# Last tile's guide scores with tokens on partitions, final window product in fp32, and re-ordered set-up work

**Profile.** One profiled execution on the slowest core, in us unless ns is written; L12 is line 12 of the kernel. 1 busy time (PEld: TensorE's weight loads), 2 busy tenths in 40 slices (PEclk: granted clock), 3 DMA queues, 4 the chain that ended last, 5 costly groups with the idle time before them and its releaser, 6 DMA issues.

```text
span 666.6 us, 21939 instructions
## 1 busy us (share of the span) xinstructions
PE 526.2 (79%) x7161; PEld 403.2 (60%) x7161; DVE 542.3 (81%) x3180; ACT 485.0 (73%) x3653; POOL 300.1 (45%) x533
## 2 busy tenths in 40 slices
PE   4677788888888888887888888888888888888762
PEld 2556566666666666665666666666666666666541
DVE  6556888888888888888888888888888888887787
ACT  2677777777777777877777787777777777777731
POOL 2433444544444454444445444444544444444332
PEclk9999999999999999996555555555555555555555
DMA  7000000000000000000000000000000000000000
GB/s 208 3 2 6 6 7 11 9 10 10 11 5 7 11 10 9 11 9 6 6 9 11 10 10 9 10 3 11 9 10 10 11 9 3 10 10 10 10 1 12
DMA packets 15319, 8.94 MB, mean 13 GB/s; under 512 B 1314, under 2 KB 15076, under 8 KB 15204
## 3 DMA queue, kind: packets, MB, share of 16 engines
q1 hardware_dynamic: 14532, 7.02, 3.8%
q10 hardware_dynamic: 672, 0.52, 0.3%
HBM read 3.48 MB, written 2.10 MB: 8 GB/s over the span
## 4 chain that ended last, share of the span: by engine, by line
PE 59%; ACT 32%; issue 4%; DVE 3%; POOL 1%; DMA 0%; POOLq 0%; DVEq 0%
PE U L1034 15%; PE ZP L1038 13%; ACT guess L437 10%; PE DN L1034 8%; PE Z L1034 7%; ACT HF L426 7%; ACT h_near L427 6%; PE TA L1034 5%; PE TA L1135 5%; PE Z L1038 3%; PE DN L1135 2%; PE ZP L1034 1%; ACT xn_hi L442 1%; ACT post_a_hi L442 1%; ACT pre_a_hi L442 1%
## 5 line engine op out<-in xcount | busy, mean ns | idle before, releaser
L1034 PEld LDWEIGHTS Z<-guess,wh_parts 128*128 128x128 bf16 x3069 | 161.2, 105 | 215.5 <-issue 175.0
L437 ACT ACTIVATE guess<-ZP 128x4 f16<-128x4 f32 x1023 | 177.4, 173 | 134.0 <-PE ZP L1038 132.3
L1038 PE MATMUL ZP<-h_near,wh_low 128*128 128x4 f16 x1023 | 167.8, 164 | 109.4 <-ACT h_near L427 104.6
L530 DVE TENSOR_TENSOR h_lo<-HF,guess 128x4 f16<-128x4 f32 x1024 | 165.8, 162 | 100.6 <-ACT HF L426 80.2
L1034 PE MATMUL Z<-guess,wh_parts 128*128 128x4 f16 x3069 | 226.3, 167 | 0.0
L427 ACT ACTIVATE h_near<-Z 128x4 f16<-128x4 f32 x1024 | 172.9, 169 | 0.0
L1038 PE MATMUL Z<-h_lo,wh_low 128*128 128x4 f16 x1023 | 167.8, 164 | 0.0
L426 ACT ACTIVATE HF<-Z 128x4 f32<-128x4 f32 x1024 | 161.8, 158 | 0.1
L1061 PEld LDWEIGHTS <-wh_low 128*128 128x128 f16 x1023 | 141.1, 138 | 7.9
L1073 PEld LDWEIGHTS <-wh_low 128*128 128x128 f16 x1023 | 106.5, 104 | 0.0
L343 POOL TENSOR_TENSOR n_r<-n_mv,p_mhalf 128x1 f32<-128x1 f32 x64 | 35.2, 550 | 69.0 <-DVE n_mv L549 69.0
(11 more groups left out here) (263 smaller groups left out, 1330.4 us busy)
## 6 DMA issues: line engine op xcount, KB each, us to landing
result<-X SPq DMA_DIRECT2D x32, 64.0 KB, 1.5
emb_before<-emb SPq DMA_DIRECT2D x30, 62.0 KB
X<-x SPq DMA_DIRECT2D x3, 512.0 KB, 6.9
emb_before<-emb SPq DMA_DIRECT2D x30, 2.0 KB
X<-x SPq DMA_DIRECT2D x1, 448.0 KB, 4.1
w<-w_up_t ACTq DMA_DIRECT2D x1, 256.0 KB, 3.2
w<-w_down_t ACTq DMA_DIRECT2D x1, 256.0 KB, 3.9
wmats<-window_mats SPq DMA_DIRECT2D x1, 192.0 KB, 4.2
```

The source lines that it names most:

```text
L437: nc.scalar.activation(guess[par][:, cols], (Z[par] if first else ZP)[:, cols], ACT.Tanh).then_inc(guess_ready, 1)
L530: nc.vector.tensor_tensor(h_lo[par][:, cols], HF[:, cols], guess[par][:, cols], ALU.subtract).then_inc(hlo_ready, 1)
L1034: return nc.tensor.matmul(dst, stationary, moving, start=start, stop=stop, skip_group_check=True)
L1038: return nc.tensor.add_instruction(mybir.InstMatmult(name=nc.get_next_instruction_name(), start_tensor_calc=start, stop_tensor_calc=stop, ...
```

**Starting point.**

| what | value |
|---|---|
| median of 3 runs | 668.33 us (668.32 to 668.40) |
| profiled execution | 668.43 us, span 666.6 us |
| PE busy | 526.2 us (79%) |
| DVE (VectorE) busy | 542.3 us (81%) |
| ACT (ScalarE) busy | 485.0 us (73%) |
| POOL (GpSimd) busy | 300.1 us (45%) |
| chain that ended last | PE 59%, ACT 32%, issue 4%, DVE 3%, POOL 1% |
| first input copy of the recurrence (PE ZP L1034) | starts at 17.00 us |
| the same of the second tile | starts at 36.46 us |
| load of the up weights | 256 KB on ScalarE's queue, 3.2 us from issue to landing |

**Computes.**

```python
def ternary_linear(x, w):                     # weights to -1, 0, 1
    alpha = mean(abs(w))
    w_q = sign(w) * (abs(w) > 0.5 * alpha)
    return (x / (rms(x) + 1e-8)) @ w_q.T
x = x + 0.5 * ffn(layernorm(x))               # "pre": up, gelu, down, ternary weights
x = x + rnn(layernorm(x))                     # h = tanh(xt + h @ Wh.T + b), 1024 steps
x = x + 0.5 * ffn(layernorm(x))               # "post"
x = x + 0.5 * (layernorm(layernorm(x)) * g + b)   # the routed attention has cap = 4 // 16 = 0 tokens
e = layernorm(x)
d = e[t+1] - e[t]                             # differences of neighbouring tokens
n, m = d / |d|, tanh(2 * |d|)
s = softmax(2 * cos(n, guides))               # 64 guides
blend = 0.6 * n + 0.4 * s @ guides
x = x + sum_over_last_8(weight * m * blend) / sum_over_last_8(weight * m)
x = x + 0.5 * (layernorm(layernorm(x)) * g + b)
```

**Change tried.**

- In the head, the loads of both weight matrices are issued on SyncE's queue, behind the first tile, instead of on ScalarE's. ScalarE makes the absolute values of the up weights with their sum, and their signs; VectorE then makes each half of the ternary up weights in one operation from those two. The first part of the split of the recurrent weights is placed ahead of the square sum.
- In the first three tiles the set-up of the 64 directions, the waits for constants and the shift matrices are placed in other turns, and fp32 copies of those vectors and of one window matrix are kept.
- The last tile's difference is also made transposed. Its scores are one fp32 product of it with the 64 vectors, with tokens on partitions and 64 columns wide; the division by the magnitude is the scale of the tanh. The exponentials are 64 wide, their sum comes with them, and they are transposed for the product with their values.
- The last tile's window product is one fp32 product added to two fp16 products of the tile before, in a bank of its own.
- In the drain the stages of the last two tiles have other keys.

```diff
-            third_last_end = {1: 1, 3: 6.1, 4: 9.1, 5: 9.15, 6: 9.2, 7: 9.3, 8: 36.25, 9: 36.3, 10: 36.4}
+            third_last_end = {1: 1, 3: 6.1, 4: 9.1, 5: 9.15, 6: 9.2, 7: 9.3, 8: 41.1, 9: 41.2, 10: 41.25}
             second_last = {0: 1.1, 2: 2.05, 3: 2.1, 4: 3.1, 5: 6.05, 7: 1.2, 8: 7.5, 12: 8.5, 13: 8.6, 14: 12.5, 15: 18.5,
-                           16: 18.6, 17: 18.7, 18: 25.1, 19: 25.2, 20: 31, 22: 34.2, 24: 36.1, 26: 36.2, 27: 41.5,
-                           28: 41.6, 29: 44.1, 30: 44.2, 31: 47.2}
-            second_last_end = {0: 48.4, 1: 48.5, 2: 48.6, 3: 56.2, 4: 59.2, 5: 61.6, 6: 60.1, 7: 61.5, 8: 62.5, 9: 68.5,
+                           16: 18.6, 17: 18.7, 18: 25.1, 19: 25.2, 20: 31, 22: 34.2, 24: 36.1, 26: 36.2, 27: 40.5,
+                           28: 41.3, 29: 43.5, 30: 44.5, 31: 55.2}
+            second_last_end = {0: 41.35, 1: 55.5, 3: 56.1, 4: 59.2, 5: 61.6, 6: 59.3, 7: 59.5, 8: 60.2, 9: 68.5,
                                10: 68.6}
+            final = {19: 41.4, 17: 55.3, 18: 55.4}
...
-                placed.append((k + (31 if k <= 10 else 29), TILES + 1, "traj", k))
+                placed.append((final.get(k, k + (31 if k <= 10 else 29)), TILES + 1, "traj", k))
...
+        def is_last(r):
+
+            return isinstance(r, int) and r == TILES + 1
+
         def scores(r, width, stage):
 
-            bank = HF[:, 0:D + 1] if r == TILES + stage else A
-            return bank[:, 0:width]
+            if is_last(r):
+                return (HF if stage == 1 else Z[1])[:, 0:width]
+            return A[:, 0:width]
...
             sp.dma_start(X[:, 0:D], x[0:P, :]).then_inc(S["in_x0"], 16)
+            sp.dma_start(w32[:, 0, :], wup_t).then_inc(S["in_up"], 16)
+            sp.dma_start(w32[:, 1, :].rearrange("p (b d) -> p b d", b=BLOCKS),
+                         wdown_t.rearrange("(b p) d -> p b d", p=P)).then_inc(S["in_down"], 16)
             sp.dma_start(id32[:], ident32).then_inc(S["in_id"], 16)
...
+                if k == 0 and r == -1:
+                    act.wait_ge(S["in_up"], 16)
+                    nc.scalar.activation(wtmp[:, 0, :], w32[:, 0, :], ACT.Abs,
+                                         accum_out=absum[:, 0:1]).then_inc(S["abs"], 1)
+                    nc.scalar.activation(wsign[:], w32[:, 0, :], ACT.Sign).then_inc(S["sign"], 1)
...
+                if k == 14 and traj and is_last(r):
+                    high(step_T[:], Z[0][:, 0:P], "stepT", "stepTs", 1)
...
+                if k == 20 and traj and is_last(r):
+                    after(act, "dots", n_b)
+                    after(act, "imag", n_b)
+                    nc.scalar.activation(th[:, 0:GUIDES], HF[:, 0:GUIDES], ACT.Tanh, scale=imag[:]).then_inc(S["th"], 1)
...
+                if k == 27 and traj and is_last(r):
+                    high(ex_hi[0:GUIDES, :], ZP[0:GUIDES, 0:P], "exT", "exhi", 1)
...
-            act.dma_start(w32[:, 0, :], wup_t).then_inc(S["in_up"], 16)
-            act.dma_start(w32[:, 1, :].rearrange("p (b d) -> p b d", b=BLOCKS),
-                          wdown_t.rearrange("(b p) d -> p b d", p=P)).then_inc(S["in_down"], 16)
...
+                        split_rest(0)
                     if k == 18:
-                        split_rest(0)
...
-                if k in (22, 24) and traj:
+                if k in ((22,) if is_last(r) else (22, 24)) and traj:
...
+                    if traj and is_last(r):
+                        g = slice(0, GUIDES)
+                        after(dve, "rec0", n_b)
+                        nc.vector.scalar_tensor_tensor(ex[:, g], th[:, g], 1.0, rec[:, g], ALU.add, ALU.mult,
+                                                       accum_out=esum[:]).then_inc(S["ex"], 1)
+                    if traj and not is_last(r):
                         after(dve, "rec1", n_b)
                         nc.vector.scalar_tensor_tensor(ex[:], th[:], 1.0, rec[:], ALU.add,
...
+                    if traj and is_last(r):
+                        after(dve, "ex", n_b)
+                        nc.vector.reciprocal(rsum[:], esum[:]).then_inc(S["rsum"], 1)
+                        after(dve, "rsum", n_b)
+                        nc.vector.tensor_scalar(c2[:], rsum[:], mw[pb][:], GUIDE * LO, ALU.mult,
+                                                ALU.mult).then_inc(S["c2"], 1)
+                        low(ex_lo[0:GUIDES, :], ZP[0:GUIDES, 0:P], ex_hi[0:GUIDES, :], "exhi", "exlo", n_b)
+                        after(dve, "vn", n_b)
+                        after(dve, "c2", n_b)
+                    if traj and not is_last(r):
                         low(ex_lo[:], ex[:], ex_hi[:], "exhi", "exlo", n_b)
...
+                        after(dve, "infl" if is_last(r) else "c2", n_b)
                         nc.vector.scalar_tensor_tensor(v[pb][:, 0:D], scores(r, D, 1), c2[:], vn[:], ALU.mult,
                                                        ALU.add).then_inc(S["v"], 1)
...
-            def sum_weights(loaded, i):
-
-                dve.wait_ge(S[loaded], 16)
-                nc.vector.tensor_reduce(absum[:, i:i + 1], w32[:, i, :], mybir.AxisListType.X, ALU.add,
-                                        apply_absolute_value=True).then_inc(S["abs"], 1)
-
             def thresholds(i):
 
                 dve.wait_ge(S["thr_sum"], i + 1)
-                for sign in (0, 1):
+                for sign in (0, 1)[:i + 1]:
                     nc.vector.tensor_scalar(thr[:, 2 * sign + i:2 * sign + i + 1], (A, HF)[i][:, 0:1],
                                             (0.5 - sign) / (FF * D), None, ALU.mult).then_inc(S["thr"], 1)
 
-            def ternary_weights(w, i, part, parts):
-
-                c = slice(part * FF // parts, (part + 1) * FF // parts)
-                n = 2 * i + 1 - part if i else part + 1
-                dve.wait_ge(S["thr"], 2 * i + 2)
-                nc.vector.tensor_scalar(wtmp[:, i, c], w32[:, i, c], thr[:, 2 + i:3 + i], None,
-                                        ALU.is_lt).then_inc(S["below"], 1)
-                dve.wait_ge(S["below"], n)
-                nc.vector.scalar_tensor_tensor(w[:, c], w32[:, i, c], thr[:, i:i + 1], wtmp[:, i, c], ALU.is_gt,
+            def up_weights():
+
+                dve.wait_ge(S["sign"], 1)
+                dve.wait_ge(S["thr"], 1)
+                for c in (slice(0, FF // 2), slice(FF // 2, FF)):
+                    nc.vector.scalar_tensor_tensor(up_w[:, c], wtmp[:, 0, c], thr[:, 0:1], wsign[:, c], ALU.is_gt,
+                                                   ALU.mult).then_inc(S["tern"], 1)
+
+            def down_weights():
+
+                dve.wait_ge(S["thr"], 3)
+                nc.vector.tensor_scalar(wtmp[:, 1, :], w32[:, 1, :], thr[:, 3:4], None, ALU.is_lt).then_inc(S["below"], 1)
+                dve.wait_ge(S["below"], 1)
+                nc.vector.scalar_tensor_tensor(down_w[:], w32[:, 1, :], thr[:, 1:2], wtmp[:, 1, :], ALU.is_gt,
                                                ALU.subtract).then_inc(S["tern"], 1)
...
+                    nc.vector.tensor_copy(ghat32[:], A[:, 0:GUIDES]).then_inc(S["gprep"], 1)
...
+                if k == 1 and last and r == TILES + 2:
+                    after(pe, "gprep", 19)
+                    after(pe, "v", r - 2)
+                    mm(scores(r, D, 2), wmat32[:], v[pc][:, 0:D], False, True).then_inc(S["win"], 1)
...
+                    if r > TILES:
+                        mm(Z[0][:, 0:P], emb[1 - par][:], minus_before[:], True, False)
                 if k == 8 and traj and r >= TILES:
                     after(pe, "emb", r - 1)
                     mm(step_of(r), minus_four[:], emb[par][:], False, True).then_inc(S["diff"], 1)
-                if k == 16 and traj:
+                    if r > TILES:
+                        mm(Z[0][:, 0:P], emb[par][:], minus_four[:], False, True).then_inc(S["stepT"], 1)
...
+                if k == 19 and traj and is_last(r):
+                    after(pe, "stepTs", 1)
+                    mm(HF[:, 0:GUIDES], step_T[:], ghat32[:], True, True).then_inc(S["dots"], 1)
...
+                if k == 26 and traj and is_last(r):
+                    after(pe, "ex", r - 1)
+                    nc.tensor.transpose(ZP[0:GUIDES, 0:P], ex[:, 0:GUIDES], id32[:]).then_inc(S["exT"], 1)
+                if k == 28 and traj and is_last(r):
+                    after(pe, "exlo", r - 1)
+                    infl = scores(r, D, 1)
+                    g = slice(0, GUIDES)
+                    mm(infl, ex_hi[g, :], guide_val[g, 0, 0:D], True, False)
+                    mm(infl, ex_hi[g, :], guide_val[g, 1, 0:D], False, False)
+                    mm(infl, ex_lo[g, :], guide_val[g, 0, 0:D], False, True).then_inc(S["infl"], 1)
...
```

More of the change, by code:

```diff
@@ L82, in build @@
         wtmp = sb("wtmp", [P, 2, FF])
+        wsign = sb("wsign", [P, FF])
         absum = sb("absum", [P, 2])
@@ L169, in build @@
                   "in_x0", "in_x1", "in_x", "in_up", "in_down", "in_id", "in_mask", "in_r", "in_b1", "in_b", "in_g", "in_i16", "in_c", "in_ln",
```

(77 more changed lines are left out.)

73 lines of the change are left out of this document (33 added, 40 removed).

**Estimate beforehand.** The prediction took the chain alternating between TensorE and ScalarE through 32 recurrence tiles as nearly untouched, so only head and drain could move: 668.3 - 0.35 - 0.15 - 1.8 = 666.0 us, range 664.8 to 667.1.

**Outcome.** Faster: a run takes 0.56% less time than it did.

The changed kernel takes 664.45 us as the median of four runs (664.28 to 664.97), against 668.33 us before in the same comparison: a ratio of 0.9944 with a 95% interval of 0.9932 to 0.9956, or 3.9 us less. The profiled execution took 664.97 us with a span of 663.2 us; it is the slowest of the four, and the likely reason shows in its head.

A forecast was written before the change was run, and what follows sets the result against it.

The forecast's parts named there:

- Its three parts: Head minus 0.35 us, moving the set-up of the 64 direction vectors minus 0.15, drain minus 1.8.
- +0.6 us between the exponentials and the last v: Drain: a transpose of about 0.45 added, the row sum leaves, VectorE has the other tile's operations queued: plus 0.6 us.
- the later issue of the weight loads: Head: the absolute sum moves to ScalarE behind a load issued later, estimated to cost 0.1 us.
- The drain was forecast at -1.8: Drain of the last tile, all its terms from the last difference to the final residual: minus 1.8 us.
- From the difference to the tanh of the scores: Drain: fp32 products beside the magnitude replace transpose, split and fp16 products; 4.61 to 2.9 us, minus 1.7.
- one reciprocal of 64 columns instead of two: Drain, at the exponentials: one reciprocal replaces two that take 0.96 us in all, minus 0.45.
- From v to the last residual: End of the drain: the split goes, but VectorE's queue holds nearly all of the time; minus 0.1 to 0.3 us.
- The head was forecast at -0.35: Ahead of the first step: one operation per weight half, no wait for the second half, earlier split, later load; minus 0.35 us.
- where I had priced 0.25: Head: the wait for the second half of the up weights goes, some 0.25 us.
- where I had priced 0.2: Head: taking the 0.41 us split off its place behind the square sum gives some 0.2 us more.
- The first tiles were forecast at -0.15: First three tiles: moving the set-up of the 64 direction vectors, minus 0.15 us.
- The way to the other side: Recurrence: a wait left by moved one-off work shifts 32 tiles by 0.1 us each, giving 669.2 us; slower given 0.04.

**Why the prediction was right in direction and too small.**

The forecast was 666.0 us, 2.3 less than before, with a range down to 664.8. The kernel took 664.45, 3.9 less. The main cause of the measured outcome is the drain of the last tile: the change of the drain alone, on the kernel before, gave 2.35 of the 3.9 us (666.02 us against 668.37). The rest is the head, 0.90 us alone (667.47), and the first three tiles, 0.30 us alone by the time (668.07) and 0.57 to 0.75 by the traces. The three add up to 3.55 us; the remaining 0.3 stays open. It is of the size by which the 28 tiles from the fourth on differ between these kernels (543.83 to 544.07 us), though their instructions there are the same but for one wait. The forecast's range ended 0.35 us above what was measured. Its three parts all pointed the right way, and all three were too small. Two terms make up most of the miss: +0.6 us between the exponentials and the last v, which came out at -0.03, and the later issue of the weight loads, priced as 0.1 us lost, which gained about 0.6.

**The drain was forecast at -1.8 and measured -2.3.**
- From the difference to the tanh of the scores I said -1.7, and it was -1.81 (4.61 to 2.80 us). The mechanism is as forecast: the transpose, the split and the fp16 products that stood behind the magnitude are replaced by an fp32 product beside it, and the division is folded into the tanh. In the changed kernel the fp32 score product runs at 653.06 to 653.69 and the scale is ready at 653.78, so the magnitude, not the product, now ends last.
- For the exponentials, one reciprocal of 64 columns instead of two: said -0.45, measured -0.40.
- From the exponentials to v, the vector that goes into the window sum, I said +0.6, and it was -0.03 (2.01 to 1.98). This is the term that was mis-sized in the drain. I charged a transpose, and that came: 0.46 us from its start to the next operation. I named the row sum as leaving, but gave it no value of its own, and it was worth as much as the transpose: before, the row sum came with the product and two VectorE operations followed it, so that v started 1.00 us after the product's start; now they are done beforehand and v starts 0.53 us after it. And I charged VectorE's queue by the durations of its operations. The six records from the split of the other tile to the scale behind the row sum have 1.36 us in all (0.30, 0.34, 0.21, 0.15, 0.15 and 0.21) but run from 655.20 to 656.24, in 1.04 us, beside the transpose and the high copy. That copy ends at 656.07 and the low part starts at 656.16, so the queue cost at most 0.09 us.
- From v to the last residual I said -0.1 to -0.3, and it was +0.03. VectorE's queue holds this stretch, as forecast. But the fp32 product is not worthless there: with the split and two fp16 products put back in place of the fp32 one, the stretch took 2.44 us instead of 1.97 and the kernel 665.00 us. Of these 0.47 us, 0.27 are a longer record of the window's scale beside an addition on GpSimd, the rest the low part's slot in VectorE's queue.
- How much of the drain is order and how much is operations: with the split of the second last tile's v set back ahead of the tanh, the tanh came 0.41 us later and 0.07 of it came back. The drain took only 0.19 us more (24.54 against 24.35 us), since TensorE happened to run a stretch of it at twice the rate (0.15 us), and the time does not tell the kernels apart (664.57 us). So by the trace this one key carries some 0.34 of the 2.3 us. The other keys were not tried one by one, so how much of the rest is order and how much is operations stays open.
- Behind the last residual another 0.12 us went, which I had at nothing: GpSimd starts its power operation for the last norm 1.28 us after the residual's start before and 1.17 us after it now.

**The head was forecast at -0.35, and measured -0.90 alone.** The step that failed is the one that priced the later issue of the weight loads as a loss of 0.1. It is the largest gain of the head, 0.64 us (0.57 when each kernel is held against the kernel before that ran beside it). Before, the weights went out on ScalarE's queue in the same moment as the first tile on SyncE's, and the first tile took 2.9 us to land; with the weights behind it on the same queue it took 1.9 us. The first statistics start at 2.62 instead of 3.67 us, so the operations that make the up weights no longer stand behind those of the first tile on VectorE. With the two loads put back on ScalarE's queue and all else as in the changed kernel, the first tile took 3.2 us, the first input copy moved from about 16.0 to 16.83, and the kernel took 665.09 us, 0.64 more. The Trainium skill, page "DMA: Bandwidth & Descriptors", section "Queues, rings and completion order", says that each DMA engine takes turns, packet by packet, between the queues that have work for it, and that SyncE and ScalarE each own one ring on the same 16 engines; the 1.9 against 2.9 and 3.2 us agree with that. No run separates the shared queue from the later issue: the new order changes both.

The operations themselves came out as forecast in sum. Without the 0.1 for the later load I had 0.45 for them, and with the loads put back the way from the first statistics to the first input copy was 0.42 us shorter (12.91 against 13.33). Part of this is luck. Up to ScalarE's work on the second half of the up products, where I had priced 0.25, it was 0.16; from the square sum on, where I had priced 0.2 for the split moved ahead of it, it was 0.12; the other 0.14 came between the two, where I had nothing.

The price of the new order is that the chain now hangs on the landing of the up weights. That landing varied, counted from the issue: 2.7 to 2.8 us in three traces with the new order, with first input copies at 15.94, 16.07 and 15.99 us, and 3.4 us in the profiled execution of the changed kernel, with 16.68. This is why the profile of the changed kernel shows only 0.32 us in the head. It would also account for its time (664.97) above the other three (664.28 to 664.60), of which there is no trace. Whoever reads that one profile finds my 0.35 confirmed, which it was not.

**The first tiles were forecast at -0.15, and the trace has -0.75.** The forecast gave 0.15 for moving the set-up of the 64 direction vectors, without a working. What it mis-sized are two extra TensorE transposes, short operations of 0.26 and 0.37 us. In turns where TensorE's other products already fill the step, each delays the next hidden state by its whole length: the two steps took 0.87 and 0.98 us and take 0.61 now, 0.26 and 0.37 us less. In the two changed kernels that kept the old placement (with only the drain changed, and with only the head changed) both steps stayed long, and in each that had the new placement both were short. Another 0.09 and 0.12 us went from two other steps, and 0.12 came back in two near the end of tile 1 (0.66 and 0.67 instead of 0.60). Those 0.09 are not the placement's, since they are gone with only the head changed too, nor are the other 0.12, which are gone in every variant. So about 0.5 of the 0.75 us is the placement's. Alone it gave 0.30 us by the time (668.07 against 668.37), an interval that includes no change.

**The way to the other side did not occur in its size.** It priced a wait left in the recurrence at 0.1 us for each tile. Such a step exists once: in tile 4, where the wait for the rest of the input was moved, one step takes 0.67 us instead of 0.61. From the start of tile 3 to that of tile 31 the changed kernel takes 543.83 us and the kernel before 543.84.

**What to carry to other kernels.**

When a chain step is priced against a busy in-order engine, take the distances from start to start of that engine's records, not the sum of their durations, and count what is removed behind the step as well as what is put in front of it. An extra operation on the engine that closes a recurrence cost its whole length in a full turn here and nothing in the turn it was moved to, so look at the step lengths, one by one, before discounting it. Here it paid to issue the load that the first chain needs ahead of the bulk loads and on the same queue, and a head that hangs on a load's landing needs several traces before a few tenths of a microsecond are read from it.

**What the runs showed of the hardware that I had not expected.**

- A 64 KB load from HBM took 1.9 us from issue to landing with the 256 KB weight loads issued 0.46 us and more after it on the same queue, and 2.9 to 3.2 us with them on another queue at the same time.
- The landing of the same 256 KB load, issued at 1.17 to 1.18 us in the same place of the same queue, took from 2.66 to 3.40 us in four executions.
- Records of VectorE overlap: an operation that waits for nothing starts 0.08 to 0.10 us before the record ahead of it has ended (655.40 + 0.34 against 655.66; 655.66 + 0.21 against 655.78). The Trainium skill, page "VectorE: DVE Perf Modes", section "The DRAIN you can't avoid", says that the next operation does not start until the pipe is empty, and that one that is not held starts earlier. The trace agrees with the second half, and durations of records can't be added up.
- A VectorE operation on 128x1 operands (the window's scale) took 0.43 us when it started 0.04 us into an addition of 128x128 on GpSimd, and 0.16 us in the other 31 tiles of that trace, in 29 of them beside a small power operation of GpSimd. So the large addition is what goes with the delay, not any work on GpSimd; in the same trace another 128x1 operation took 0.36 instead of 0.15 us beside the same addition. That it waits for the addition is not shown by a run of its own.
- The granted clock did not tell TensorE's rate. At 0.50 in the changed kernel and at 1.00 with only the drain changed, fp16 products of 128 columns start 0.11 us apart in the drain (128 columns in 0.107 us is 1.2 GHz). The same products start 0.05 us apart (2.4 GHz) only for a few us at a recorded 1.00 just before the record falls to 0.50. Where this fell into the drain, it gave 0.11 and 0.15 us; in the tiles of the recurrence, whose steps stayed at 0.61 us, nothing.
- An fp32 product pair of 128x128 took 0.77 to 0.79 us in this stage and an fp16 product 0.31, yet the fp32 one was the shorter way, as the split that the fp16 form needs cost more (2.44 against 1.97 us from v to the residual).
